# A post-norm decoder layer on eight cores: self-attention scores as f32 row-tile products, roots by Ln, Exp and one Newton round, cross-attention in 32 by 32 tiles

## The chip, the cores and the metric

The kernel runs on the eight cores of one Trainium2 chip. Each core has TensorE (PE: matrix products, with weight loads recorded apart as PEld), VectorE (DVE), ScalarE (ACT), GpSimd (POOL) and SyncE (SP, which issues the DMAs here). Products are written to PSUM, eight banks of 512 f32 columns by 128 partitions; everything else lies in SBUF. The cores share nothing: each takes 4 of 32 sequences and all the weights. The metric is the device time in microseconds of the slowest core.

## What is computed

One decoder layer on x, 32 sequences of 128 tokens by 256 features, with a context of the same shape. 16 heads of 16 features everywhere.

```python
def _L0_attn_ref(x, w_qkv, w_proj):
    qkv = x @ w_qkv.T                        # q, k, v by head
    q = _rms_norm(q); k = _rms_norm(k)       # t * rsqrt(mean(t*t) + eps), over 16 features
    attn = softmax(einsum('bhnd,bhmd->bhnm', q, k) * scale)
    y = einsum('bhnm,bhmd->bhnd', attn, v)
    Vn = v / maximum(norm(v), 1e-12)
    y = y - sum(y * Vn, -1, keepdims=True) * Vn
    return out @ w_proj.T                    # out is y with heads side by side
def _L0_xattn_ref(query, key, value, ...):   # all with biases
    # attention inside blocks of 8 tokens: token n sees the 8 context tokens of its block
    scores = einsum('bhnqd,bhnkd->bhnqk', q, k) / sqrt(dk)
    out = einsum('bhnqk,bhnkd->bhnqd', softmax(scores), v)
def _L0_ffn_ref(x, w_gate, w_up, w_down):    # int weights times 1/127, hidden size 768
    return (silu(x @ wg.T) * (x @ wu.T)) @ wd.T
x = _layernorm(x + attn(x)); x = _layernorm(x + xattn(x, ctx)); x = _layernorm(x + ffn(x))
```

## The kernel before

Every engine has one program, a list of calls written out by hand, and an engine works through its list strictly in that order. The argument t (0 to 3) is the sequence; p is a pair of sequences; waits are on named semaphores ahead of the instruction. So whatever waits holds up all that stands behind it on its engine. PSUM banks are handed out by small tables (QKV_BANK and so on), and a product that reuses a bank waits until its last reader is done.

**Self-attention.** `qkv(t)` gives the 768 columns of q, k and v with f32 products (L853 512 columns, L854 256). A product with two f32 operands shows as two records per call. ACT squares them (`square`, L295) and copies v out; DVE sums the squares by head (L561), and `roots` finds 1/sqrt by the integer trick and three Newton rounds (L572 to L590, thirteen small operations, the third call for sequences 2 and 3 together). `normalise` (L599) scales q and k. Then q and k are split into an f16 high and low part (`stack_hi` on ACT, L307; `k_lo` on DVE and `q_lo` on POOL, both L482), turned by 16 f16 transposes (`turn_stacks`, L873), copied out (`turned_q` DVE L613, `turned_k` ACT L314), and `scores(t, half)` (L890) makes eight f16 products of 64 rows into two banks; `exps(t, half)` (L323) reads them before the second half may be written. `weighted_values` (L914), `turn_yt` (L923), `remove_value` on DVE (L625 to L638), `turn_y` (L929), `proj` (L838), `residual1` (L665) with statistics, POOL's 1/sqrt of the variance (L489, L491) and `norm1` (L650) follow.

**Cross-attention.** `key(p)` and `value(p)` make keys by feature and values by token. Keys are then spread by eight DMAs from k_t_in into k_heads, 32 KB a partition, zero but for one head per 16 rows (POOL clears it, L533). Values go to DRAM and back by 2 and 16 DMAs into v_heads (DVE clears it, L747). `query(t)` is copied with its bias by DVE (`query_out`, L743). `cross_scores(t)` first writes the block mask (L1001, four products of 512 columns) and then eight f32 products of 256 columns, each for 32 tokens (L1007). `cross_max` (L674, L678) subtracts the maximum; `cross_exp` (L366); four f32 transposes (`turn_weights`, L1015); `weights_out` (L373); `cross_values` (L1026), 16 f32 products of 68 columns; `residual2` (L687 to L694).

**FFN.** `gate_up(u, m)` and `down(u, m)` for a pair u and a sixth m of the hidden units, with x and the hidden values split in a high and a low part. `weights_float` (L360) turns the integer weights to floats on ACT.

Of the kernel before, what the change touches and what calls it, by code (L numbers as in the profile page):

```python
# [14 lines left out]
ALU = mybir.AluOpType  # L15
ACT = mybir.ActivationFunctionType
# [20 lines left out]
NQ = H // QUAD  # L37
# [9 lines left out]
RSQRT_MAGIC = 0x5F3759DF  # L47
NEWTON = 12
ROOTS = ((0, 1), (1, 1), (2, 2))
YSTEPS = 5  # L50
WARM_COLS = 512
WARM_UPS = 8

QKV_BANK = (0, 6, 0, 6)
T_BANK = (2, 2, 0, 0)
S_BANK = 2
Y_BANK = (4, 6, 4, 2)
X_BANK = (5, 1, 5, 3)
KEY_BANK = (4, 5)
VALUE_BANK = (5, 7)  # L60
WARM_BANK = 1
X2_BANK = (0, 1, 5, 3)
GU_BANKS = (6, 7)
DOWN_BANK = (0, 1)


def decoder_layer(nc, x_feat, x_rows, ctx_feat, w_qkv, w_proj, w_q, w_kv, b_q, b_kv, w_gate, w_up, w_down, out):
    v_dram = nc.dram_tensor("v_scratch", [NT, P, H * XW], F32).ap()
# [22 lines left out]
    with ctx:  # L91
# [7 lines left out]
        bias_qk = place("bias_qk", [P, 2, C], F32)  # L99
        bias_v = place("bias_v", [P, D], F32)  # L100
        identf = place("identf", [P, P], F32)
        identh = place("identh", [P, P], F16)
        minus_half = place("minus_half", [P, 1], F32)
        off_block = place("off_block", [P, NG, GB, BLK], BF16)
# [4 lines left out]
        squares = place("squares", [P, 3 * D], F32)  # L109
        qk_n = place("qk_n", [P, 2, 2 * D], F32)  # L110
        q_stack = place("q_stack", [P, 2, H, 4, DH], F16)
        k_stack = place("k_stack", [P, 2, H, 4, DH], F16)
        q_t = place("q_t", [P, 2, H // 2, P], F16)
        k_t = place("k_t", [P, 2, H // 2, P], F16)
# [7 lines left out]
        sums = place("sums", [P, NT, 3 * H], F32)  # L122
        mean_sq = place("mean_sq", [P, NT, 2 * H], F32)
        rs_half = place("rs_half", [P, NT, 2 * H], I32)
        rs = [place(f"rs_{n}", [P, NT, 2 * H], F32) for n in range(4)]
        rs_sq = place("rs_sq", [P, NT, 2 * H], F32)
        rs_u = place("rs_u", [P, NT, 2 * H], F32)
        v_sq = place("v_sq", [P, NT, H], F32)
# [9 lines left out]
        k_t_in = place("k_t_in", [P, C, NT, P], F32)  # L138
        k_heads = place("k_heads", [P, C, NT, HC, P], F32)
        v_tok = place("v_tok", [P, NT, H, XW], F32)  # L140
        v_heads = place("v_heads", [P, NT, NG, QUAD, NQ, XW], F32)
        xq = place("xq", [P, 2, C, P], F32)
        x_max, x_inv = (place(name, [P, NT, H], F32) for name in ("x_max", "x_inv"))
        x_exp = place("x_exp", [P, 2, NQ, QUAD, G], F32)
        p_t = place("p_t", [P, 2, NQ, P], F32)

# [41 lines left out]
        def _(sp):  # L188
# [11 lines left out]
            def load_wqkv(c):  # L200
                sp.dma_start(wqkv[:, c, :], w_qkv[:, c, :]).then_inc(sem(f"wqkv{c}"), 16)
# [16 lines left out]
            def load_ffn(n):  # L218

                if n == 2:  # L220
                    sp.wait_ge(sem("qkv_done"), NT)
# [17 lines left out]
            def spread_values(t):  # L239

                if t == 0:
                    sp.wait_ge(sem("v_zero"), 1)
# [969 lines left out]
```

## Time and profile before

| | |
|---|---|
| median of three runs | 99.24 us (93.48, 99.24, 99.42) |
| the profiled execution | 93.16 us |
| its span on the slowest core (core 6) | 91.3 us |
| spans of the eight cores | 89.6 to 91.3 us |
| PE, DVE, ACT, POOL busy | 76.3, 69.5, 48.3, 27.5 us |
| products recorded | 784 |
| moved by DMA | 8.19 MB in 8153 packets |

The three runs lie in two groups, one at 93.48 and two near 99.3; the profiled execution belongs with the first. The span runs from the first to the last instruction of a core. Busy time of PE counts records that overlap, so it is no measure of how full the array is; the starts of its records are.

### The profile page before, as it was taken

How to read it: one execution, taken by the hardware profiler on the slowest of the kernel's cores; microseconds unless marked ns; L12 is line 12 of the kernel's file. 1: busy time of each engine (PE TensorE's matmuls, PEld its weight loads, DVE VectorE, ACT ScalarE, POOL GpSimd, SP SyncE). 2: the span in 40 equal slices, each digit the busy share in tenths (PEclk: the TensorE clock that was granted, in tenths of full speed). 3: DMA queues.
4: the chain of work that ended last, by engine and by line, in shares of the span. 5: the costliest groups of instructions: out<-in, count | busy, mean ns of one | idle time of the engine just before them, and what ended most of it. 6: DMA issues, size and time to landing. Idle time of an engine off the chain costs nothing.

```text
span 91.3 us, 2086 instructions; the slowest of 8 cores (89.6 to 91.3 us)
## 1 busy us (share of the span) xinstructions
PE 76.3 (84%) x784; PEld 55.7 (61%) x784; DVE 69.5 (76%) x182; ACT 48.3 (53%) x85; POOL 27.5 (30%) x48
## 2 busy tenths in 40 slices
PE   4959999947969959899999797979897999999400
PEld 1225578515557837576759464854677999999400
DVE  2950099989578969697598998978869997899860
ACT  5000431775495699975852345173699756655000
POOL 6999600422200361803500032530003300033060
PEclk9999999999999999999999999999999999999975
DMA  2899999820500065227765888000000000000302
GB/s 19 258 169 244 334 323 294 124 17 0 179 0 4 11 146 68 35 29 97 101 71 47 182 226 355 7 0 0 0 7 0 0 0 11 0 0 0 115 35 80
DMA packets 8153, 8.19 MB, mean 90 GB/s; under 512 B 3408, under 2 KB 7120, under 8 KB 8144
## 3 DMA queue, kind: packets, MB, share of 16 engines
q1 hardware_dynamic: 8144, 8.07, 38.3%
q8 instruction: 6, 0.10, 0.4%
q14 instruction: 3, 0.02, 0.1%
HBM read 6.46 MB, written 1.08 MB: 83 GB/s over the span
## 4 chain that ended last, share of the span: by engine, by line
PE 46%; DVE 23%; ACT 12%; issue 6%; DMA 5%; POOL 2%; POOLq 1%; SPq 0%
PE ps L838 18%; PE ps L1068 6%; PE ps L853 5%; DMA x_in<-in_x_feat 5%; DVE rs_u L587 3%; PE ps L1007 3%; DVE rs L590 2%; DVE st L643 2%; PE ps L854 2%; PE ps L873 2%; DVE sums L561 2%; DVE rs_sq L585 2%; ACT k_t L314 2%; ACT squares L295 2%; DVE qk_n L599 2%
## 5 line engine op out<-in xcount | busy, mean ns | idle before, releaser
L489 POOL TENSOR_SCALAR ve<-mv 128x1 f32<-128x1 f32 x12 | 2.8, 237 | 38.7 <-DVE mv L645 38.6
L853 PE MATMUL ps<-wqkv,x_in 128*128 128x512 f32 x16 | 9.7, 688 | 1.2 <-DMA x_in<-in_x_feat 1.1
L482 POOL TENSOR_TENSOR q_stack<-qk_n,q_stack 128x512 f16<-128x512 f32 x4 | 5.1, 1275 | 17.5 <-ACT q_stack L307 17.5
L295 ACT ACTIVATE squares<-ps 128x768 f32<-128x768 f32 x4 | 3.2, 811 | 11.5 <-PE ps L854 11.5
L561 DVE TENSOR_REDUCE sums<-squares 128x48 f32<-128x768 f32 x4 | 3.8, 948 | 7.1 <-ACT squares L295 7.1
L323 ACT ACTIVATE e<-ps 128x1024 f32<-128x1024 f32 x8 | 8.2, 1023 | 1.9 <-PE ps L890 1.7
L491 POOL TENSOR_TENSOR rstd<-ve,minus_half 128x1 f32<-128x1 f32 x12 | 7.0, 580 | 1.0
L650 DVE TENSOR_SCALAR x_tok<-x_tok,mv,rstd 128x256 f32<-128x256 f32 x12 | 5.1, 433 | 2.5 <-POOL rstd L491 2.4
L533 POOL MEMSET k_heads<- 128x8192 f32 x1 | 6.9, 6925 | 0.0
L838 PE MATMUL ps<-x_hi,wgate 128*128 128x256 f32 x24 | 6.7, 301 | 0.0
L387 ACT ACTIVATE silu<-ps 128x256 f32<-128x256 f32 x12 | 4.5, 383 | 3.9 <-PE ps L838 3.6
L838 PE MATMUL ps<-x_lo,wgate 128*128 128x256 f32 x24 | 6.2, 280 | 0.0
L838 PE MATMUL ps<-x_lo,wup 128*128 128x256 f32 x24 | 6.2, 280 | 0.0
L838 PE MATMUL ps<-x_hi,wup 128*128 128x256 f32 x24 | 6.1, 278 | 0.0
L854 PEld LDWEIGHTS ps<-wqkv,x_in 128*128 128x128 f32 x16 | 3.3, 208 | 4.5 <-issue 4.5
L1068 PE MATMUL ps<-wdown,hid_hi 128*128 128x256 f32 x24 | 5.8, 280 | 0.0
L1068 PE MATMUL ps<-wdown,hid_lo 128*128 128x256 f32 x24 | 5.8, 280 | 0.0
L710 DVE SCALAR_TENSOR_TENSOR hidden_f<-ps,silu 128x256 f32<-128x256 f32 x12 | 4.9, 418 | 1.2 <-ACT silu L387 0.8
L643 DVE BATCH_NORM_STATS2 st<-x_tok 128x6 f32<-128x256 f32 x12 | 5.1, 427 | 0.4
L398 ACT ACTIVATE hid_hi<-hidden_f 128x256 fp32r<-128x256 f32 x12 | 4.8, 416 | 1.1 <-DVE hidden_f L710 1.0
L717 DVE TENSOR_TENSOR hid_lo<-hidden_f,hid_hi 128x256 fp32r<-128x256 f32 x12 | 4.8, 417 | 0.5 <-ACT hid_hi L398 0.3
L854 PE MATMUL ps<-wqkv,x_in 128*128 128x256 f32 x16 | 5.2, 411 | 0.0
(103 smaller groups left out, 203.3 us busy)
## 6 DMA issues: line engine op xcount, KB each, us to landing
wqkv<-in_w_qkv SPq DMA_DIRECT2D x2, 384.0 KB, 5.2
raw<-in_w_gate SPq DMA_DIRECT2D x1, 768.0 KB, 9.3
raw<-in_w_up SPq DMA_DIRECT2D x1, 768.0 KB, 6.7
raw<-in_w_down SPq DMA_DIRECT2D x1, 768.0 KB, 8.1
v_scratch<-v_tok SPq DMA_DIRECT2D x2, 272.0 KB, 2.7
v_heads<-v_scratch SPq DMA_DIRECT2D x16, 34.0 KB, 2.8
x_in<-in_x_feat SPq DMA_DIRECT2D x4, 128.0 KB, 6.4
x_tok<-in_x_rows SPq DMA_DIRECT2D x4, 128.0 KB, 6.4
```

Of the source, the lines that this page charges most:

```text
L295: act.activation(squares[:, :], ps[:, b:b + 2, :].rearrange("p b n -> p (b n)")[:, 0:3 * D], ACT.Square, scale=SQUARE_SCALE).then_inc(sem( ...
L323: act.activation(e32[:, t % 2, half, :], ps[:, S_BANK:S_BANK + 2, :].rearrange("p b n -> p (b n)"), ACT.Exp, scale=SCORE_SCALE).then_inc(s ...
L482: return eng.tensor_tensor(stack[:, t % 2, :, lo, :], src, stack[:, t % 2, :, hi, :], ALU.subtract)
L491: pool.tensor_tensor(rstd[n - 1][:, t:t + 1], ve[n - 1][:, t:t + 1], minus_half[:, :], ALU.pow)\
L533: pool.memset(k_heads[:, :, :, :, :], 0.0).then_inc(sem("k_zero"), 1)
L561: dve.tensor_reduce(sums[:, t, :], heads(squares[:, :]), AX.X, ALU.add).then_inc(sem("sums"), 1)
L643: dve.bn_stats(st[n - 1][:, t, :], src).then_inc(sem(f"st{n}"), 1)
L650: return dve.tensor_scalar(x, x, mv[n - 1][:, t, 0:1], rstd[n - 1][:, t:t + 1], ALU.subtract, ALU.mult)
L838: i = pe.matmul(dst, lhs, rhs, start=n == 0, stop=n == len(parts) - 1)
L853: pe.matmul(ps[:, b, :], lhs, wqkv[:, c, 0:2 * D], start=first, stop=last)
L854: mm = pe.matmul(ps[:, b + 1, 0:D], lhs, wqkv[:, c, 2 * D:3 * D], start=first, stop=last)
L1068: i = pe.matmul(ps[:, DOWN_BANK[t], 0:D], part[:, m, t, :], wdown[:, m, :], start=m == 0 and part is hid_hi, stop=m == M - 1 and part is h ...
```

## The change

On self-attention, `qkv` is split into `qk(t)` and `vv(p)`. `first_root(t)` on ACT takes exp(-0.5 ln(mean + eps)) and `refine(t)` on DVE one Newton round of three operations (its factor of -2 per root goes into the 1/4 of the exponential's scale). The f16 parts are gone: four f32 transposes (`turn_qk`), one copy of the keys, and two copies of the queries with the odd or the even heads multiplied by 0 (`parity`), so that a strip of 32 rows holds two heads and one product of 32 rows by 256 columns gives both. `scores(t)` makes eight of these into four banks, and `exps` reads two banks each.

On cross-attention, k_heads, v_heads and the DRAM buffer are gone, with their clears and 26 DMAs. `key_out` writes keys twice, with parity. `cross_scores` takes strips of 32 rows and blocks of 32 tokens: 16 mask products of 128 columns and 32 f32 products of 64 columns. The scores less their maximum are turned by DVE in blocks of 32 by 32 (`turn_scores`), `cross_exp` writes the weights from there, and `cross_values` is 64 f32 products of 32 rows, 32 tokens and 17 columns. The value bias is added by POOL to x1 after it has been turned (`add_value_bias`); `query_out` and `value_out` move from DVE to ACT. There are 11 warm-up products instead of 8, the loads stand in another order, banks and the order of all lists are new.

```diff
-ROOTS = ((0, 1), (1, 1), (2, 2))
+REFINE = 3
-WARM_UPS = 8
+WARM_UPS = 11
...
+            def first_root(t):
...
+                act.activation(log_ms[:, t, :], sums[:, t, :], ACT.Ln, bias=eps[:, :]).then_inc(sem("log_ms"), 1)
+                act.wait_ge(sem("log_ms"), t + 1)
+                act.activation(rs0[:, t, :], log_ms[:, t, :], ACT.Exp, scale=-0.5).then_inc(sem("first_root"), 1)
...
+                for n in range(2):
+                    act.activation(q_m[:, t % 2, :, n, :], ps[:, T_BANK[t], 0:D].rearrange("p (c t) -> p c t", c=C),
+                                   ACT.Copy, scale=parity[:, n:n + 1]).then_inc(sem("q_out"), 1)
...
+            def refine(t):
...
+                dve.tensor_tensor(rs_sq[:, t, :], rs0[:, t, :], rs0[:, t, :], ALU.mult).then_inc(sem("norm"), 1)
...
+            def turn_scores(t):
...
+                dve.transpose(x_turn[:, t % 2, :, :].rearrange("p h k -> p (h k)"),
+                              x_less[:, t % 2, :, :].rearrange("p h k -> p (h k)")).then_inc(sem("x_less_turned"), 1)
...
+                for c in range(C):
+                    for s in range(P // VW):
+                        rows = slice(VW * s, VW * (s + 1))
+                        i = pe.matmul(ps[:, S_BANK + s, c * D:(c + 1) * D], k_f[rows, t % 2, c, :],
+                                      q_m[rows, t % 2, c, :, :], start=True, stop=True)
...
+                for c in range(C):
                     for g in range(NG):
...
+                        for s in range(STRIPS):
+                            rows = slice(VW * s, VW * (s + 1))
+                            i = pe.matmul(ps[toks, XS_BANK + s, 2 * c * G:2 * (c + 1) * G], xq[rows, t % 2, c, toks],
+                                          k_m[rows, c, :, t, toks], start=False, stop=c == C - 1)
...
+                for h in range(H):
...
                     for g in range(NG):
...
+                        i = pe.matmul(ps[toks, X_BANK[t], h * XW:(h + 1) * XW], p_t[toks, t % 2, at, :],
+                                      v_tok[toks, t, h, :], start=True, stop=True)
```

How the order moves, at three places. First PE from its first products to the first scores; before:

```order
L853 MATMUL ps<-wqkv,x_in 128x512
L854 MATMUL ps<-wqkv,x_in 128x256
L838 MATMUL ps<-ctx_in,wxkv 128x256 x4
L838 MATMUL ps<-wxkv,ctx_in 128x256 x4
L853 MATMUL ps<-wqkv,x_in 128x512
L854 MATMUL ps<-wqkv,x_in 128x256
L853 MATMUL ps<-wqkv,x_in 128x512
L854 MATMUL ps<-wqkv,x_in 128x256
L873 MATMUL ps<-identh,q_stack 128x128 x8
L873 MATMUL ps<-identh,k_stack 128x128 x8
```

and after, where L851 is `qk`, L840 `vv` and then `key`, L876 `turn_qk`, L888 `scores`:

```order
L1069 MATMUL ps<-zeros 128x512 x11
L851 MATMUL ps<-wqkv,x_in 128x512 x4
L840 MATMUL ps<-wqkv,x_in 128x256 x4
L876 MATMUL ps<-identf,qk_n 128x128 x4
L840 MATMUL ps<-ctx_in,wxkv 128x256 x4
L851 MATMUL ps<-wqkv,x_in 128x512 x2
L876 MATMUL ps<-identf,qk_n 128x128 x4
L888 MATMUL ps<-q_m,k_f 128x256 x8
```

The first turn now stands behind two `qk` and one `vv`, ahead of `key(0)`, and `value(0)` has gone far back.

Second DVE's start. Before, from the first sums to the first normalised q and k (the rs rows repeat three times):

```order
L561 TENSOR_REDUCE sums<-squares 128x48
L572 TENSOR_SCALAR mean_sq<-sums 128x32
L573 TENSOR_SCALAR v_sq<-sums 128x16
L576 TENSOR_SCALAR rs_half<-mean_sq 128x32
L579 RECIPROCAL v_inv<-v_sq 128x16
L581 TENSOR_SCALAR rs_81<-rs_half 128x32
L585 TENSOR_TENSOR rs_sq<-rs_81 128x32
L587 SCALAR_TENSOR_TENSOR rs_u<-rs_sq,mean_sq 128x32
L590 SCALAR_TENSOR_TENSOR rs_82<-rs_u,rs_81 128x32
```

and after, the same stretch whole:

```order
L593 TENSOR_REDUCE sums<-squares 128x32
L610 TENSOR_TENSOR rs_sq<-rs_82 128x32
L612 SCALAR_TENSOR_TENSOR rs_u<-sums,rs_sq 128x32
L615 SCALAR_TENSOR_TENSOR rs<-rs_u,rs_82 128x32
L623 TENSOR_TENSOR qk_n<-ps,rs 128x512
```

Normalising follows the three operations at once, where before the sums of the next sequence stood ahead of it.

Third DVE on the cross-attention of sequences 2 and 3, around `norm2` of sequences 0 and 1; before:

```order
L743 TENSOR_TENSOR xq<-ps,bias_qk 128x256
L650 TENSOR_SCALAR x_tok<-x_tok,mv_95,rstd_101 128x256 x2
L743 TENSOR_TENSOR xq<-ps,bias_qk 128x256
L674 TENSOR_REDUCE x_max<-ps 128x16
L678 TENSOR_TENSOR x_exp<-ps,x_max 128x4x4x32
L701 TENSOR_TENSOR x_lo<-ps,x_hi 128x2x128 x2
```

and after:

```order
L686 TENSOR_REDUCE x_max<-ps 128x16
L691 TENSOR_TENSOR x_less<-ps,x_max 128x512
L662 TENSOR_SCALAR x_tok<-x_tok,mv_94,rstd_100 128x256
L700 STREAM_TRANSPOSE x_turn<-x_less 128x512
L662 TENSOR_SCALAR x_tok<-x_tok,mv_94,rstd_100 128x256
L686 TENSOR_REDUCE x_max<-ps 128x16
L691 TENSOR_TENSOR x_less<-ps,x_max 128x512
L720 TENSOR_TENSOR x_lo<-ps,x_hi 128x2x128 x2
L700 STREAM_TRANSPOSE x_turn<-x_less 128x512
```

The two copies of the queries have left DVE and a transpose per sequence has come.

## Rows read from the trace of the kernel before

**Rows 1.** Cores: us from first to last instruction, mean granted TensorE clock

```profile
core 6: 91.3 us, clock 0.981
```

**Rows 2.** Busy us by stretch: length, then PE, PEld, DVE, ACT, POOL, clock, DMA

```profile
6.00:45.90 39.90, 35.74 (x316) 24.36 (x316) 28.59 (x81) 24.73 (x38) 14.16 (x13) 1.00 0.53 118
45.90:65.00 19.10, 16.98 (x247) 11.29 (x246) 17.07 (x45) 8.44 (x15) 3.31 (x8) 1.00 0.44 105
...
69.60:85.50 15.90, 15.90 (x140) 15.61 (x132) 13.83 (x40) 9.60 (x24) 2.61 (x7) 1.00 0.01 2
```

**Rows 3.** Chain that ended last, its start: start us, us, what

```profile
5.97 2.08 PE ps L853 x2
...
10.49 0.82 ACT squares L295
...
14.78 0.19 DVE rs L590
...
15.75 0.68 DVE qk_n L599
...
21.07 1.05 PE ps L873 x16
```

**Rows 4.** Timeline of PE, warm-ups and qkv(1): start us, us, engine, line, operation, count

```profile
1.24 3.59 PE L1086 MATMUL ps<-zeros 128*128 128x512 f16 x8 [1.24 <-DVE zeros L746]
...
10.29 1.02 PE L853 MATMUL ps<-wqkv,x_in 128*128 128x512 f32 x2
```

**Rows 5.** Timeline of ACT: exponential (0, 1), two back to back, the table load

```profile
28.30 1.02 ACT L323 ACTIVATE e<-ps 128x1024 f32<-128x1024 f32 x1 [0.77 <-PE ps L890]
...
44.11 0.60 ACT L331 ACTIVATE yt<-ps 128x512 f32<-128x512 f32 x1 [0.22 <-PE ps L914]
44.61 1.02 ACT L323 ACTIVATE e<-ps 128x1024 f32<-128x1024 f32 x1
...
66.51 1.28 ACT L387 ACT_TABLE_LOAD   x1
```

**Rows 6.** Timeline of DVE: start of remove_value(2)

```profile
45.93 0.41 DVE L625 TENSOR_TENSOR y_tmp<-ps,v_unit 128x256 f32<-128x256 f32 x1
```

**Rows 7.** Timeline of PE, cross-attention and FFN

```profile
46.10 0.40 PE L890 MATMUL ps<-q_t,k_t 64*128 64x128 f16 x8
46.43 0.40 PE L1001 MATMUL ps<-own_block,off_block 128*32 128x512 bf16 x4
46.66 1.04 PE L1007 MATMUL ps<-k_heads,xq 128*32 128x256 f32 x16
...
55.23 0.68 PE L1026 MATMUL ps<-v_heads,p_t 128*32 128x68 f32 x32
55.85 0.66 PE L1015 MATMUL ps<-identf,x_exp 128*128 128x128 f32 x4
...
64.97 0.36 PE L838 MATMUL ps<-x_hi,wgate 128*128 128x256 f32 x1
...
75.33 0.29 PE L838 MATMUL ps<-x_hi,wgate 128*128 128x256 f32 x1
...
85.34 0.28 PE L1068 MATMUL ps<-wdown,hid_lo 128*128 128x256 f32 x1
```

**Rows 8.** Groups by line and shape: busy us, mean ns, idle before

```profile
L678 DVE TENSOR_TENSOR x_exp<-ps,x_max 128x512 f32<-128x512 f32 x4 | 2.8, 692 | 0.1
...
L331 ACT ACTIVATE yt<-ps 128x512 f32<-128x512 f32 x4 | 2.4, 596 | 1.2 <-PE ps L914 1.2
...
L352 ACT ACTIVATE k_t_in<-ps,bias_qk 128x256 f32<-128x256 f32 x4 | 1.7, 496 | 0.0
...
L743 DVE TENSOR_TENSOR xq<-ps,bias_qk 128x256 f32<-128x256 f32 x4 | 1.7, 415 | 0.4 <-PE ps L838 0.4
L338 ACT ACTIVATE yf<-ps 128x256 f32<-128x256 f32 x4 | 1.6, 393 | 4.0 <-PE ps L929 4.0
```

More of the change, by code:

```diff
@@ L36 @@
 QUAD = 4
-NQ = H // QUAD
+STRIPS = P // VW
 XW = DH + 1
@@ L399, in hidden_top @@
                     .then_inc(sem("hid_hi"), 1)
+            act.preload_act_table_set("natural_log_exp_and_others")
             square(0)
+            first_root(0)
             square(1)
-            stack_hi(0)
-            weights_float(0)
-            square(2)
-            stack_hi(1)
-            turned_k(0)
-            square(3)
-            exps(0, 0)
-            key_out(0)
-            exps(0, 1)
-            stack_hi(2)
-            turned_k(1)
+            v_out(0)
+            first_root(1)
+            square_v(0)
+            query_feat(0)
+            key_feat(0)
+            key_out(0)
+            square(2)
+            query_feat(1)
+            first_root(2)
+            exps(0, 0)
+            key_feat(1)
+            exps(0, 1)
+            square(3)
+            v_out(1)
+            square_v(1)
             yt_out(0)
+            query_feat(2)
+            key_feat(2)
             exps(1, 0)
-            stack_hi(3)
             exps(1, 1)
-            turned_k(2)
+            first_root(3)
             yt_out(1)
-            key_out(1)
-            y_feat(0)
-            exps(2, 0)
-            turned_k(3)
-            y_feat(1)
-            exps(2, 1)
-            x1_feat(0)
+            value_out(0)
+            exps(2, 0)
+            y_feat(0)
+            exps(2, 1)
+            query_feat(3)
+            key_feat(3)
+            y_feat(1)
+            key_out(1)
             yt_out(2)
@@ L429, in _ @@
             exps(3, 1)
+            value_out(1)
+            yt_out(3)
+            x1_feat(0)
+            y_feat(2)
+            query_out(0)
             x1_feat(1)
-            yt_out(3)
-            y_feat(2)
+            query_out(1)
+            y_feat(3)
             cross_exp(0)
-            y_feat(3)
-            weights_out(0)
+            weights_float(0)
+            x1_feat(2)
             cross_exp(1)
-            weights_out(1)
-            x1_feat(2)
+            query_out(2)
+            weights_float(1)
             x1_feat(3)
-            weights_float(1)
+            query_out(3)
+            cross_exp(2)
             x2_feat(0)
             x2_feat(1)
-            cross_exp(2)
-            weights_out(2)
+            weights_float(2)
             cross_exp(3)
```

681 lines of the change are left out of this document (314 added, 367 removed).

## The prediction, made before the changed kernel had run

> **What bounds the kernel now.** I read the spans of the cores first (core 6, 91.3 us [rows 1]), then the chain that ended last, then the busy time by stretch and the timelines of PE, DVE and ACT between the chain's turning points. The profiled execution took 93.16 us, 1.9 more than its span; the sums below are made against it. It belongs with the run of 93.48, not with the median of 99.24, which is 6.5% above it.
>
> The span falls into four stretches.
> - To 6.0 us PE warms up and waits for x.
> - 6.0 to 45.9: self-attention, up to the start of `remove_value(2)` on DVE [rows 6]. No engine is full: PE's records cover 35.7 of 39.9 us, DVE's 28.6, ACT's 24.7 [rows 2]. The chain shows why. `qkv(0)` begins at 5.97, its squares at 10.49, the third Newton round ends at 14.97, q and k are normalised at 16.43, and only at 21.07 are they turned [rows 3]. PE meanwhile does work that isn't urgent. The second exponential of sequence 0 ends at 29.32 [rows 5].
> - 45.9 to 65.0: cross-attention. DVE is busy 17.07 of 19.1 us, PE's records cover 16.98 [rows 2]: both near full, DVE the fuller, since PE's records overlap.
> - 65.0 on: the FFN. PE's records cover 15.90 of 15.90 [rows 2], the first `gate_up` at 64.97, `gate_up(1, 0)` at 75.33, the last product at 85.34 [rows 7]; residual, norm and store take the rest, 5.9.
>
> **The change, part by part.**
>
> *First scores.* `qkv(0)` took from 5.97 to 10.49 because its first records ran at half rate: two of 512 columns took 2.08 us at 5.97, 1.02 at 10.29 [rows 3, 4]. The warm-ups, at 3.59 us for 8 of 512 columns [rows 4], run at some 1.2 GHz too, the lower level, although the granted clock reads 1.00. Eleven take 4.9 us and close the gap that stood between them and the first product. Then `qk(0)`, four records of 512 columns, takes 1.7 us (late rate) to 3.5 (early rate); I take 2.2, done at 8.2 instead of 10.49.
>
> Then to normalised q and k: square of 512 columns 0.5 (0.60 less the 0.1 by which back-to-back ACT operations overlap, 44.11 and 44.61 [rows 5, 8]), sums 0.6, logarithm and exponential of 32 columns, which no row shows. Their bounds are DVE's 0.19 for 32 columns [rows 3] and a 256-column ACT copy's 0.39 [rows 8]; I take 0.22 each. Three DVE operations at 0.22, normalising 0.6, handovers 0.25: 3.1 us, against 5.9 before (10.49 to 16.43). So q and k of sequence 0 stand at 11.3.
>
> Now ACT's list sets the pace. Between the first square and the end of `exps(0, 1)` it holds three squares 1.5, three `first_root` 1.35, `v_out` and `square_v` 1.0, two `query_feat` at 0.86 (two 256-column copies with a scale from memory, priced like the 0.50 with a bias from memory [rows 8] less overlap), two `key_feat` 0.6, `key_out(0)` 1.75, two exponentials 1.84: 9.8 us. With 2.0 of waits, for sums(0) and for `vv(0)`, it is done at 8.2 + 11.8 = 20.0, against 29.3: minus 9.3.
>
> From there to `remove_value(2)`: before 16.6 us (29.3 to 45.9). After, ACT must do `square(3)`, `v_out`, `square_v`, three `yt_out` and `value_out(0)` 3.5, two each of `query_feat`, `key_feat` and `y_feat` 2.9, `key_out(1)` 1.75, four exponentials 3.7, one `first_root` 0.45: 12.3, plus 1.2 of waits. Then `turn_yt(2)` behind `proj(1)` 0.75, and `residual1(1)` ahead on DVE 1.05: 15.3. PE's own work up to there (`qk` 6.9, `vv` 3.4, turns 1.8, keys and one `value` 5.2, four `scores` 3.6, and the rest) is near 28 us from 6.0, so it ends about 34 and isn't the bound by itself. `remove_value(2)` would start at 35.3. A walk through lists leaves out small waits; I add 1.7 and take 37.0: **minus 8.9**.
>
> *scores.* Eight f16 products take 0.33 us a half (46.10 to 46.43 [rows 7]), 0.67 a sequence. After, eight f32 products of 256 columns in 16 records. Four products of the same width in four column tiles take a quarter of the time: 16 records from 46.66 in 1.04 [rows 7]. If strips of rows do the same it is 0.9; if their four loads of 128 columns go one after the other, the nearest row is a record with such a load, 0.11 to 0.17 (four turns in 0.66 [rows 7]), 16 times that is 1.8 to 2.6. I take 0.9. The turns fall from 1.05 [rows 3] to about 0.5. Together nil; at the upper bound 1 to 1.7 us a sequence, half of it hidden behind ACT.
>
> *Cross-attention, 45.9 to 65.0.* On DVE four `query_out` of 0.415 [rows 8] go, 1.4 with overlap; three transposes of 512 columns come before `x2_rest(1)`. Their nearest row is the subtraction over 512 columns, 0.69 [rows 8], 0.6 back to back; bounds 0.3 and 1.4. Plus 1.8, minus 1.4: 19.4 instead of 19.0. DMAs and clears here are hidden now and save nothing. On PE `turn_weights` (0.5) goes, masks and scores (0.23 and 1.0 [rows 7]) become 16 + 64 small records, `cross_values` (32 records in 0.61, 55.23 to 55.85) 128 of 17 columns. A quarter of the columns in four tiles may cost from a quarter of 19 ns to all of 19 ns a record: 0.6 to 2.4 us. I take 9 ns, 1.1 for `cross_values` and 0.7 for scores with masks. PE then has no more work than before, and DVE still covers it. `gate_up(0, 0)` is at 37.0 + 19.4 = 56.4: **plus 0.4**.
>
> *To `gate_up(1, 0)`.* 10.4 us now (64.97 to 75.33 [rows 7]). Two `turn_weights` with their copies and waits go, `weights_float(2)` moves ahead; but ACT loads a table twice (1.28 each [rows 5]), by itself and once by hand ahead of `hidden_top(0, 3)`, and DVE still owes `residual2(2)` and `(3)`. I take 9.7: **minus 0.7**. The rest, 10.1 and 5.9, stays.
>
> *POOL.* `add_value_bias(1)` to `(3)` stand ahead of `rstd2(0)`, and `(3)` waits for `turn_x1(3)`. DVE has `cross_max(2)` to do meanwhile (1.3 us); without that cover it costs 1.
>
> Sum: span 91.3 - 8.9 + 0.4 - 0.7 = 82.1; with 1.9, **84.0 us**, 10% under the profiled execution.
>
> **Rivals.**
> - *ACT holds the front.* ACT gets 9 us more of small work in self-attention, and every miss in its list delays all. For it: 24.7 us busy before becomes nearly 30 in 31. Against: the walk charges it already. Five more us of waits give 89.
> - *Small records don't shrink.* Price each at 25 ns: 4 x 208 x 25 ns = 20.8 us against my 7.2, so 13.6 more on PE; 5 of it fits beside DVE: 84.0 + 8.6 = 92.6. Against: 32 records in 0.61 us, 19 ns [rows 7]. The Trainium skill, TensorE: Matmul & The Clock Gate, "Wait — 56ns, not 53.3ns?", says that start-to-start never drops below about 25 ns however few the columns. By that rule the time would be this rival's; the trace disagrees already for column tiles, at 19 ns.
> - *Slower: the strips don't run side by side.* `cross_values` writes four row strips to one bank. If its 128 records queue, each at the price of a whole round of four 68-column records (0.61 us over 8 rounds, 76 ns), it takes 9.7 us a sequence, 34 more in all, less 5 beside DVE: 113 us. It decides from some 36 ns a record, where PE's extra work of 14 us eats the gain. For it: no row has row strips of 32. Against: the 64-row products, eight in 0.33 us, are two strips side by side [rows 7], to two banks. The Trainium skill, TensorEngine Tiling (Array Packing), "Gotcha 1: PSUM Pressure", says that different row tiles cannot access the same bank simultaneously. By that rule this case is real; no row shows it.
> - *More gain.* Early clock full rate (0.5) and none of the 1.7 for small waits, less idle on DVE in cross-attention (up to 2): 80.
>
> **How the numbers follow.** Forecast 0.62 (81 to 88 us), ACT in front 0.14 (88 to 91), small records 0.10 (91 to 95), slower 0.06, more gain 0.08. The range 80 to 91 leaves out 0.16; it also takes in executions of the median's kind, 84.0 x 1.065 = 89.5. Measurement tells 2% from no change: 91.3 to 95.0 is the same. Faster: 0.62 + 0.14 + 0.08 + a little of the fourth, 0.86; same 0.08, slower 0.06.
>
> **What would show it.** Right: qk_n(0) near 11.3, `exps(0, 1)` done near 20, `remove_value(2)` near 37, `gate_up(0, 0)` near 56.4, `gate_up(1, 0)` 9.7 later; transposes near 0.65; `cross_values` near 1.1; DVE about 90% busy in cross-attention. Wrong: PE starts of L888 or of `cross_values` more than 20 ns apart on average, ACT idle in front, POOL's rstd as the releaser of `norm2(0)`.

## The result, and the profile after

The changed kernel is slower. On the chip of the times above it took 102.36 us (101.61 to 102.97, four runs) where the kernel before took 92.16 to 99.42: 1.105 times as long, interval 1.084 to 1.127. On another chip the same kernel took 96.1 against 92.7, 1.038 (1.033 to 1.044). In some executions of either kernel two or more cores have a lower granted clock from early on (0.8125 where a trace shows it) and take longer: the 1.105 sets executions of the change with that on all eight cores against ones of the kernel before without it, the 1.038 has it on neither side, and "undisturbed" below means a core or an execution without it. The forecast was 84.0, with 0.86 on faster and 0.06 on slower.

The profiled execution took 101.61 us. The spans and granted clocks of its cores (against [rows 1]):

```profile
core 0: 99.5 us, clock 0.780
core 1: 98.5 us, clock 0.787
core 2: 93.5 us, clock 0.893
core 3: 93.8 us, clock 0.890
```

Two things are mixed here. Six cores ran at a granted clock of 0.8125 from 5 to 11 us after their start on; their spans are 98.2 to 99.5. Cores 2 and 3 stayed at 1.00 up to 53 us. All eight then had a stretch at 0.5, which is the 1.2 GHz level. On the other chip no core showed 0.8125 in the profiled execution, and all had the 0.5. Core 2 comes first, since it shows what the change does without the 0.8125. Its busy time by stretch (length; PE, PEld, DVE, ACT and POOL; clock; DMA), to be held against [rows 2]:

```profile
6.00:36.90 30.90, 29.45 (x257) 20.33 (x256) 16.96 (x45) 23.13 (x49) 3.23 (x6) 1.00 0.59 168
36.90:53.10 16.20, 13.77 (x451) 11.37 (x449) 13.91 (x35) 8.79 (x19) 4.43 (x9) 1.00 0.02 4
53.10:65.00 11.90, 9.28 (x351) 7.59 (x353) 7.58 (x16) 5.02 (x9) 2.42 (x5) 0.50 0.02 4
65.00:70.10 5.10, 5.10 (x121) 4.84 (x117) 2.57 (x7) 2.71 (x6) 0.79 (x2) 0.50 0.01 3
70.10:88.00 17.90, 17.05 (x187) 16.25 (x179) 13.53 (x40) 9.19 (x24) 1.89 (x5) 1.00 0.03 8
```

The cross-attention was one stretch of 19.10 us with DVE busy 17.07. Now it is the second and third rows together, 28.1 us (they begin 1.1 us ahead of `remove_value(2)`), with DVE busy 21.5 and PE 23.1. Neither engine is full. The third row is wholly at 0.50. In the page of the slowest core, the groups of the small products and the instruction queue:

```profile
L1024 PE MATMUL ps<-v_tok,p_t 32*32 32x17 f32 x512 | 7.1, 196 | 1.6 <-issue 1.6
L1024 PEld LDWEIGHTS ps<-v_tok,p_t 32*32 32x32 f32 x512 | 6.4, 131 | 3.1 <-issue 2.9
...
L1010 PE MATMUL ps<-k_m,xq 32*32 32x64 f32 x256 | 4.5, 259 | 1.9 <-issue 1.9
```

```profile
q8 instruction: 10, 0.16, 0.6%
```

The same row in the page of the kernel before:

```profile
q8 instruction: 6, 0.10, 0.4%
```

These rows give packets, MB and share. "issue" is time in which an engine waited for nothing that the profile shows. L1024 is `cross_values`, L1010 the products of `cross_scores`. Instructions come to an engine by DMA, in packets of 16384 bytes on queue 8: six before, ten now. The page of the kernel before counts 2086 instructions, that of after 3193.

The front on core 2, ACT's second exponential and DVE's start of `remove_value(2)` (before: [rows 5, 6]):

```profile
21.00 1.03 ACT L320 ACTIVATE e<-ps 128x1024 f32<-128x1024 f32 x1
```

```profile
10.74 0.69 DVE L623 TENSOR_TENSOR qk_n<-ps,rs 128x512 f32<-128x512 f32 x1
...
37.98 0.42 DVE L637 TENSOR_TENSOR y_tmp<-ps,v_unit 128x256 f32<-128x256 f32 x1 [0.33 <-issue]
...
45.94 0.70 DVE L700 STREAM_TRANSPOSE x_turn<-x_less 128x512 f32<-128x512 f32 x1
...
54.89 0.26 DVE L707 RECIPROCAL x_inv<-ps 128x16 f32<-128x16 f32 x1 [1.69 <-PE ps L1024]
```

Up to 37.98 this is the forecast's timetable. The last row is where it leaves it: DVE, which was to cover PE, waits 1.69 us for `cross_values(1)`. PE at that place (before: [rows 7]):

```profile
48.32 0.89 PE L1024 MATMUL ps<-v_tok,p_t 32*32 32x17 f32 x84
50.36 0.55 PE L1024 MATMUL ps<-v_tok,p_t 32*32 32x17 f32 x44 [1.14 <-issue]
50.84 1.16 PE L840 MATMUL ps<-x1f,wxq 128*128 128x128 f32 x8
51.93 0.83 PE L1024 MATMUL ps<-v_tok,p_t 32*32 32x17 f32 x76
53.91 0.93 PE L1024 MATMUL ps<-v_tok,p_t 32*32 32x17 f32 x52 [1.15 <-issue]
...
57.60 2.08 PE L840 MATMUL ps<-x1f,wxq 128*128 128x128 f32 x8
...
65.20 0.58 PE L840 MATMUL ps<-x_hi,wgate 128*128 128x256 f32 x1
```

84 records run in 0.89 us, then PE stands still for 1.14 us in the middle of one call, although the call waits for nothing behind its first product. The same after 76 records of the next call. In the trace these stops lie behind the 1211th, 1467th and 1723rd instruction of PE, 256 apart, and on queue 8 a packet of 16384 bytes, 0.9 to 1.3 us long, begins at 47.62, 51.46 and 55.03; PE goes on 2.74, 2.45 and 2.20 us after these starts. On all cores of this run and of a0_again below, PE goes on 2.2 to 2.8 us after the start of the latest packet at the borders behind the 1211th, 1467th, 1723rd and 1979th instruction. A packet is 256 instructions, if all have one length. A product of f32 operands is two weight loads and two products, four instructions, so the 64 products of one `cross_values` are one packet. PE runs through them faster than the next is there. The two `query` rows, 1.16 us at clock 1.00 and 2.08 at 0.5, show what the lower clock costs an ordinary product. In this kernel the first `gate_up` waits for all that, at 65.20.

### The profile page after: what moved, and what is told of

The parts are those of the page before. It is cut to its first block, busy times and chain, and to the rows that moved or that the text cites. A ratio compares the mean times of both kernels' runs of the same rounds, so it can differ in the third digit from the quotient of the medians.

```text
span 99.5 us, 3193 instructions; the slowest of 8 cores (93.5 to 99.5 us)
## 1 busy us (share of the span) xinstructions
PE 87.6 (88%) x1347; PEld 68.9 (69%) x1347; DVE 57.0 (57%) x149; ACT 50.3 (51%) x104; POOL 19.3 (19%) x62
## 4 chain that ended last, share of the span: by engine, by line
PE 87%; issue 5%; DVE 3%; ACT 1%; POOLq 1%; POOL 0%
PE ps L840 37%; PE ps L851 9%; PE ps L1024 7%; PE ps L1060 6%; PE ps L888 5%; PE ps L915 5%; PE ps L1069 5%; PE ps L1010 4%; PE ps L924 2%; PE ps L876 2%; PE ps L1032 2%; PE ps L946 1%; PE ps L1001 1%; PE ps L930 1%; DVE st L655 1%
## 5 line engine op out<-in xcount | busy, mean ns | idle before, releaser
L851 PE MATMUL ps<-wqkv,x_in 128*128 128x512 f32 x16 | 8.9, 696 | 0.0
L593 DVE TENSOR_REDUCE sums<-squares 128x32 f32<-128x512 f32 x4 | 2.7, 684 | 10.4 <-ACT squares L268 10.4
L1024 PE MATMUL ps<-v_tok,p_t 32*32 32x17 f32 x512 | 7.1, 196 | 1.6 <-issue 1.6
L1024 PEld LDWEIGHTS ps<-v_tok,p_t 32*32 32x32 f32 x512 | 6.4, 131 | 3.1 <-issue 2.9
L840 PE MATMUL ps<-x_hi,wgate 128*128 128x256 f32 x24 | 7.9, 344 | 0.0
L520 POOL TENSOR_TENSOR v_unit<-v_one,v_inv 128x256 f32<-128x256 f32 x4 | 2.5, 623 | 27.5 <-DVE v_inv L604 14.7
L840 PE MATMUL ps<-x_hi,wup 128*128 128x256 f32 x24 | 7.4, 322 | 0.0
L840 PE MATMUL ps<-x_lo,wgate 128*128 128x256 f32 x24 | 7.4, 322 | 0.0
L840 PE MATMUL ps<-x_lo,wup 128*128 128x256 f32 x24 | 7.4, 322 | 0.0
L351 ACT ACTIVATE xq<-ps,bias_qk 128x128 f32<-128x128 f32 x8 | 2.5, 363 | 8.2 <-PE ps L840 8.2
L851 PEld LDWEIGHTS ps<-wqkv,x_in 128*128 128x128 f32 x16 | 3.6, 233 | 3.8 <-issue 3.2
L1010 PE MATMUL ps<-k_m,xq 32*32 32x64 f32 x256 | 4.5, 259 | 1.9 <-issue 1.9
L840 PE MATMUL ps<-x1f,wxq 128*128 128x128 f32 x32 | 6.0, 348 | 0.0
L1069 PE MATMUL ps<-zeros 128*128 128x512 f16 x11 | 4.9, 632 | 1.2 <-DVE zeros L755 1.2
L840 PEld LDWEIGHTS ps<-x_hi,wgate 128*128 128x128 f32 x24 | 5.6, 235 | 0.1
```

The source lines that it names most:

```text
L840: i = pe.matmul(dst, lhs, rhs, start=n == 0, stop=n == len(parts) - 1)
L851: i = pe.matmul(ps[:, QK_BANK[t], :], x_in[:, t, c, :], wqkv[:, c, 0:2 * D], start=c == 0, stop=c == C - 1)
L1010: i = pe.matmul(ps[toks, XS_BANK + s, 2 * c * G:2 * (c + 1) * G], xq[rows, t % 2, c, toks], k_m[rows, c, :, t, toks], start=False, stop=c ...
L1024: i = pe.matmul(ps[toks, X_BANK[t], h * XW:(h + 1) * XW], p_t[toks, t % 2, at, :], v_tok[toks, t, h, :], start=True, stop=True)
L1069: pe.matmul(ps[:, WARM_BANK, 0:WARM_COLS], zeros[:, 0:P], zeros[:, :], start=True, stop=True)
```

## Experiments

The kernels ran in four groups, each on a chip of its own and beside the kernel before: a0_again to a3_quarter (before 92.5 to 93.0 us), b_many to e_split (92.3 to 93.5, median 93.1), g_front to i_both16 (92.1 and 93.2), j_floats to l_front2 (92.3 to 93.4). Where a ratio is missing, there is no interval for it.

### The change again, and what its products cost

**a0_again** is the changed kernel, unaltered, on another chip.

> The changed kernel unaltered, as the yardstick for the other three. In its first profile the granted clock fell to 0.5 for 13.7 to 17.1 us in the middle of cross-attention on every core, and stood at 0.8125 before that on six of eight; two cores at 1.00 before it ended at 93.5 us, the others at 98 to 99.5. Theory 1 (the clock makes the loss): every execution shows the fall to 0.5 at 50 to 62 us, and about 102 us. Theory 2 (the fall is an accident of that execution): executions without it, near 93 us or less.

96.1 us, 1.038 (1.033 to 1.044), spans 91.2 to 94.0. Seven cores had 17.1 us at 0.5, core 4 only 6.8, and core 4 was the shortest. Core 1 against core 4, from `remove_value(2)` to the first `gate_up`: 38.36 to 66.11 (27.8 us) and 37.84 to 63.38 (25.5). So 10 us more at 0.5 cost 2.2 us there, and 25.5 us stay with the clock at 1.00 nearly throughout.

**a1_warm8** takes the three extra warm-ups away.

```diff
-WARM_UPS = 11
+WARM_UPS = 8
```

> Eight warm-up products instead of eleven, as in the kernel before, which leaves a gap of about 1 us before the first product. If PE's unbroken work from 1.2 us on brings the 0.8125 clock, it goes or comes later, and the time is up to 5 us less. If it is the load of f32 products at large, no change within 0.5 us: the start of the first product is set by the landing of x at 5.9 us either way.

1.050 (1.041 to 1.059), 0.5 for 13.7 to 20.5 us: the three warm-ups are worth about a microsecond at most, as the intervals of the two ratios still meet, and the clock falls to 0.5 without them. On the 0.8125 this says nothing, since the profiled executions of a0_again and of this run don't show it.

**a3_quarter** leaves three quarters of the `cross_values` products out; the 16 that stay are four times as wide, so three heads in four get the weights of another head.

```diff
-                for h in range(H):
...
+                for h in range(0, H, QUAD):
                     for g in range(NG):
...
-                        i = pe.matmul(ps[toks, X_BANK[t], h * XW:(h + 1) * XW], p_t[toks, t % 2, at, :],
-                                      v_tok[toks, t, h, :], start=True, stop=True)
+                        i = pe.matmul(ps[toks, X_BANK[t], h * XW:(h + QUAD) * XW], p_t[toks, t % 2, h, :],
+                                      v_tok[toks, t, h:h + QUAD, :], start=True, stop=True)
```

> cross_values in 16 products of 68 columns, 32 rows and 32 tokens each instead of 64 of 17 columns; each gives four heads' columns from one head's weights, so the attention of three heads in four is left wrong. Records of that function fall from 512 to 128. If the cost of cross_values lies in the number of records (1.9 us at 0.8125 plus stops of 1.1 us inside a call, against 0.61 before): 4 to 8 us less. If the fall to 0.5 comes from small products it may stay, as array use is the same, and the gain is 2 to 4 us.

87.64 us, 8.5 less than the change beside it. Seven cores had no stretch at 0.5 ahead of the end. On core 1 `remove_value(2)` begins at 36.90, the first `gate_up` 21.3 us later; a call now has no stop:

```profile
47.14 0.68 PE L1021 MATMUL ps<-v_tok,p_t 32*32 32x68 f32 x32
49.74 0.68 PE L1021 MATMUL ps<-v_tok,p_t 32*32 32x68 f32 x32 [0.67 <-ACT p_t L385]
```

Its cross-attention on that core as a stretch (length; PE, PEld, DVE, ACT and POOL, as above) has DVE busy 20.06 of 21.30 us, so DVE is nearly full there:

```profile
36.90:58.20 21.30, 16.54 (x513) 13.05 (x511) 20.06 (x47) 11.91 (x24) 6.81 (x13) 1.00 0.01 4
```

**b_many** puts the many products into the kernel before, with all 128 rows and without any 32 by 32 tile.

```diff
-                        i = pe.matmul(ps[rows, X_BANK[t], n * QUAD * XW:(n + 1) * QUAD * XW], p_t[:, t % 2, n, rows],
-                                      v_heads[:, t, g, :, n, :], start=True, stop=True)
+                        for q in range(QUAD):
+                            i = pe.matmul(ps[rows, X_BANK[t], (n * QUAD + q) * XW:(n * QUAD + q + 1) * XW],
+                                          p_t[:, t % 2, n, rows], v_heads[:, t, g, q, n, :], start=True, stop=True)
```

> The kernel before, with cross_values in 64 products of 17 columns a sequence instead of 16 of 68: the same result, 128 records a call instead of 32, everything else as it was. Theory 1 (the number of records costs, through stops of PE between stretches of 128 products): the kernel before gets slower by 3 to 6 us, PE stands still for about 1.1 us inside the calls, and the clock may fall. Theory 2 (the loss is special to 32-row tiles or to the new order): at most 1 us, since 128 records at 8 to 15 ns take 1.0 to 1.9 us against 0.6.

102.33 us in its one undisturbed execution, 9.2 more than before. The clock stayed at 1.00 on six cores up to the last few microseconds, on the two others but for 3.4 us. So the number of products costs at full clock too, and more than the change does in all (3.4 us at the 1.038). Core 3:

```profile
54.27 2.73 PE L1027 MATMUL ps<-v_heads,p_t 128*32 128x17 f32 x128
58.27 0.70 PE L1027 MATMUL ps<-v_heads,p_t 128*32 128x17 f32 x23
59.68 2.55 PE L1027 MATMUL ps<-v_heads,p_t 128*32 128x17 f32 x87 [0.71 <-issue]
```

A call that took 0.61 us takes 2.7 without any stop. Here a record costs 21 ns, in the 32 by 32 tiles of the change 11 (0.89 us for 84, its first and last included). 2.1 us more in each of four calls are nearly the whole loss, so the price is another one than in the change. The stops of the first theory hardly came: five cores have none, three have one of 0.5 to 0.9 us from start to start. PE takes 2.7 us for 256 instructions here, as long as a packet takes to be of use, and that fits.

**d_wide** keeps all 64 products of the change and gives each 68 columns, so that four heads' columns come from one head's weights.

```diff
-                        i = pe.matmul(ps[toks, X_BANK[t], h * XW:(h + 1) * XW], p_t[toks, t % 2, at, :],
-                                      v_tok[toks, t, h, :], start=True, stop=True)
+                        h0 = h - h % QUAD
+                        i = pe.matmul(ps[toks, X_BANK[t], h0 * XW:(h0 + QUAD) * XW], p_t[toks, t % 2, at, :],
+                                      v_tok[toks, t, h0:h0 + QUAD, :], start=True, stop=True)
```

> The changed kernel with cross_values in 64 products a sequence still, but of 68 columns each (four heads' columns from one head's weights, overwriting each other: values wrong). Records 512 as in the changed kernel, the array four times as busy in them: a call takes 1.9 us instead of 1.1. Theory 1a (the clock falls because the small products leave the array idle): the stretch at 0.5 goes and the time is no longer, or up to 3 us less. Theory 1b (the stops and records cost by themselves): 0 to 3 us more.

94.91 us (1.02 of before), spans 89.8 to 92.8, mean clocks 0.94 to 1.00. On core 2 from `remove_value(2)` to `gate_up` 26.5 us. The time at 0.5 has gone (four cores had none, four had 3.4 to 6.8 us), four times the columns have come, and the stops are still there, shorter by what a call now takes longer:

```profile
45.83 1.03 PE L840 MATMUL ps<-wproj,yf 128*128 128x256 f32 x4
46.79 1.49 PE L1025 MATMUL ps<-v_tok,p_t 32*32 32x68 f32 x84
48.83 0.90 PE L1025 MATMUL ps<-v_tok,p_t 32*32 32x68 f32 x44 [0.54 <-issue]
```

84 records and a stop are 2.04 us here and 2.04 in the change (46.79 to 48.83, 48.32 to 50.36). On the cores with the clock at 1.00 in the first call it is 1.5 to 2.0 us here and 1.3 to 2.0 in the change. That is what waiting for a packet looks like: up to the stop wider products cost next to nothing, since the packet isn't there sooner. Behind it they do (44 records in 0.90 us instead of 0.55). The time is 1.2 us below the change's (on another chip), with the clock as in theory 1a and the stops as in 1b.

### Attempts to keep the clock or to spread the products

**a2_fill** adds eight products on the full array (128 rows, 256 f32 columns) among the small ones.

```diff
+            def fill(bank, n):
+                for i in range(n):
+                    pe.matmul(ps[:, bank, 256:512], identf[:, :], wxkv[:, 0, 0:256], start=True, stop=True)
...
+            fill(X_BANK[0], 2)
             cross_scores(1)
```

> Eight unused full-array f32 products of 256 columns (3.4 us of PE time at full clock, some of it in PE's waits) between the small ones of cross-attention. Theory 1 (the small 32 by 32 products leave the array too idle, and the clock falls to 0.5): the stretch at 0.5 goes or is shorter than 10 us, and the time falls by 3 to 7 us although work was added. Theory 3 (PE's own work is the bound and the clock a bystander): slower by 2 to 4 us.

The lower clock came later (at 62 to 69 us) and for 6.8 to 10.2 us instead of 17.1, so what runs ahead of the fall does move it. The time didn't gain: the undisturbed cores' spans were 93.5 to 95.1 (cores 2 and 3 ran at 0.8125), and the fastest execution took 97.40 us, 1.3 more than the change. Of theory 1 the clock came true and the gain did not.

**e_split** cuts each `cross_values` in two halves with `proj`, `query` or `gate_up` between them.

```diff
-            proj(3)
-            cross_values(0)
-            query(2)
-            cross_values(1)
+            cross_values(0, 0)
+            proj(3)
+            cross_values(0, 1)
+            cross_values(1, 0)
+            query(2)
+            cross_values(1, 1)
```

> The changed kernel with each call of cross_values cut in two halves and a proj, a query or a gate_up put between or around them; nothing else moves. Theory 1 (a stop comes when PE runs through 128 products faster than the next ones are fetched): the stops inside the calls shrink from 1.1 us, 2 to 4 us less. If the stops are tied to the tile form, they stay and the time is the same within 1 us.

98.14 us, 1.054 of before where the change has 1.038. Behind the 1211th and the 1979th instruction the stops stayed on all cores, 0.7 to 2.0 us from start to start. Behind the 1467th, with a `query` put in ahead, there is none on six cores, whose clock was at 0.5 by then, and one of 0.4 us on the two that still had 1.00 (0.85 to 1.6 on the undisturbed cores of the change, at either clock); behind the 1723rd three cores have none. So a few wide products between, perhaps together with the lower clock, let the packets catch up in places. The time is a miss all the same: from `remove_value(2)` to `gate_up(0, 0)` it takes 26.1 to 28.1 us, as in the change, and from there to `gate_up(1, 0)` 14.0 to 15.3 instead of 11.3 to 12.2, since what stood behind the halves came later; 0.5 lasted 13.7 to 23.9 us.

**c_f16** gives values and weights in f16, which halves the records of `cross_values`: an f16 product is one load and one product.

```diff
-        v_tok = place("v_tok", [P, NT, H, XW], F32)
+        v_tok = place("v_tok", [P, NT, H, XW], F16)
...
-        p_t = place("p_t", [P, 2, H, G], F32)
+        p_t = place("p_t", [P, 2, H, G], F16)
```

> The changed kernel with the cross weights and values kept in f16, so that each product of cross_values is one record instead of two: 256 instead of 512, same tiles, same 64 calls. Theory 1 (records): most of what the quarter-count kernel gained, 5 to 8 us less than the changed kernel, and no or one stop inside the calls. If the stops follow the count of calls or the tile form: under 2 us.

0.989 (0.982 to 0.997): against 1.038 that is over 4 us less than the change, a little under the 5 to 8 expected, and within 2% of the kernel before. On core 2 the first two calls run without a stop, in 0.64 us; one of 0.28 us in `cross_scores` and one in the third call stay. Seven cores still had 10 to 14 us at 0.5.

### One part at a time

**g_front** has the new front with the cross-attention of before behind it, spreads, masks, DRAM buffer and all.

```diff
-                            i = pe.matmul(ps[toks, XS_BANK + s, 2 * c * G:2 * (c + 1) * G], xq[rows, t % 2, c, toks],
-                                          k_m[rows, c, :, t, toks], start=False, stop=c == C - 1)
+                        i = pe.matmul(ps[rows, X_BANK[t], c * D:(c + 1) * D], xq[:, t % 2, c, rows],
+                                      k_heads[:, c, t, :, rows], start=False, stop=c == C - 1)
...
+            turn_weights(0)
             cross_values(0)
```

> The changed kernel with the cross-attention of before put back (keys and values spread by DMA, four masks of 512 columns, 8 score products of 256 columns, four transposes on PE, 16 value products of 68 columns; the value bias still added by POOL). Self-attention, loads ahead of it and the FFN are those of the change. Theory (the front gains its 8 to 9 us, the cross-attention gives it back by the number of its products and by the clock that falls to 0.5 behind it): remove_value(2) starts at 37 to 38.5, no stretch at 0.5 of over 4 us, span 83 to 86, time 85 to 88, a ratio near 0.94 to before. Rival (the whole new order, the FFN's start or the front itself costs the gain, whichever cross-attention stands there): 91 us or more. Rival (the spreading DMAs were hidden only because the front was slow): PE or DVE waits for v_heads or k_heads ahead of cross_scores(0), 88 to 91.

Undisturbed cores 86.0 to 89.2, best execution 90.95. `remove_value(2)` at 35.46 on core 1, 1.5 us ahead of the earliest that was expected; `gate_up(0, 0)` at 58.59, 23.1 us later and not 19.0. The theory has the front right and the time wrong, and the time lies just under the first rival's. ACT shows one cause on the way:

```profile
49.59 1.49 ACT L418 ACTIVATE wgate<-raw 128x1536 fp32r<-128x1536 int32 x1
51.29 0.63 ACT L393 ACTIVATE xq<-ps,bias_qk 128x128 f32<-128x128 f32 x2 [0.21 <-PE ps L867]
51.81 1.48 ACT L418 ACTIVATE wup<-raw 128x1536 fp32r<-128x1536 int32 x1
53.18 0.38 ACT L384 ACTIVATE x1f<-ps 128x256 f32<-128x256 f32 x1
```

Two conversions of weights stand ahead of the copy of x1 for sequence 3, and PE is idle 2.11 us for it. Before the change the first of them stood in self-attention.

**l_front2** moves them to where ACT is idle; **j_floats** does the same to the changed kernel.

```diff
             x1_feat(1)
+            weights_float(0)
             query_out(1)
...
             query_out(3)
+            weights_float(1)
```

> The changed front with the cross-attention of before, and the two conversions moved as beside it. In the first such run the front gained as it should (remove_value(2) at 35.5) but gate_up(0, 0) came 23.1 us later instead of 19.0, with PE idle 2.1 us on the x1 copy behind the conversions. Theory: that wait goes, gate_up(0, 0) near 57, spans 84.5 to 87 at clock 1.00, time 87 to 89, ratio to before near 0.96. Rival (the chain of x1, query, scores and transposes of sequence 2 takes 22 us by itself once the front no longer overlaps with it): gate_up(0, 0) stays near 58.5, 90 to 91 us.

> The changed kernel with two ACT calls moved: weights_float(0) from behind cross_exp(0) to behind x1_feat(1), where ACT is idle 1.6 us, and weights_float(1) from behind query_out(2) to behind query_out(3). Before the change weights_float(0) (1.48 us) stood far in front, in self-attention; the change has it in the cross-attention, where x1_feat(2) waits behind it. Theory (the two conversions are a third, smaller part of the lost gain): x1_feat(2) 1.2 us earlier, time 0 to 1.5 us below the change's, ratio to before near 1.03. Rival (the stops of PE and the lower clock set the pace there, ACT's lateness is hidden behind them): no difference, 1.038.

l_front2: seven cores 84.5 to 86.8, `gate_up(0, 0)` on core 2 at 57.14, 21.3 us behind `remove_value(2)`, on the six others 21.5 to 23.1. DVE is far from full here, and waits for PE's scores 1.5 us on core 2 and 3.3 on core 4:

```profile
35.90:57.10 21.20, 18.55 (x252) 12.90 (x252) 17.46 (x43) 12.19 (x26) 6.85 (x14) 1.00 0.46 127
```

The kernel's time is 90.32, since core 1 fell to 0.5 for 3.4 us at 45.2 and took 88.6. With clock 1.00 throughout, the new front behind the old cross-attention is some 4 to 5 us shorter than the kernel before (89.6 to 91.3 [rows 1] and the table). j_floats: 96.16, the change's own time; there the stops and the clock hide ACT's lateness, as the rival had it.

**h_roots** puts only Ln, Exp and one Newton round into the kernel before.

```diff
-NEWTON = 12
+NEWTON = 3
...
+                act.activation(log_ms[:, t:t + k, :], sums[:, t:t + k, 0:2 * H], ACT.Ln, bias=eps[:, :])\
...
+                act.activation(rs[0][:, t:t + k, :], log_ms[:, t:t + k, :], ACT.Exp, scale=-0.5).then_inc(sem("first_root"), 1)
```

> The kernel before with one part of the change alone: the roots by Ln and Exp on ACT and one Newton round of three operations on DVE. Theory (the front is a chain whose first link is q and k of sequence 0): qk_n(0) starts some 1.5 us earlier than 15.75, and 1 to 2 of it reach remove_value(2), time 1 to 2 us below before (ratio 0.98 to 0.99); most of the 9 us comes from the f32 strips, the turned order and the qk/vv split, not from the roots. Rival (the roots are the gain): 3 us or more. Rival (PE's list of before is full anyway): no difference.

0.994 (0.980 to 1.008), which can't be told from no change; spans 88.4 to 90.1. Measured from a core's first product, `remove_value(2)` comes at 37.6 to 38.7 us instead of 39.1 to 40.0: the roots give some 1.4 us of the front's gain, by difference the strips, the turns and the new lists the rest, which no run takes apart.

### A version that beats both

**i_both16** has queries and keys of the cross-attention in f16 as well (`xq` and `k_m`), **k_best** that and the two conversions moved.

```diff
-        k_m = place("k_m", [P, C, 2, NT, P], F32)
+        k_m = place("k_m", [P, C, 2, NT, P], F16)
...
-        xq = place("xq", [P, 2, C, P], F32)
+        xq = place("xq", [P, 2, C, P], F16)
```

> The changed kernel with queries, keys, weights and values of the cross-attention in f16: cross_scores 32 records a sequence instead of 64, cross_values 64 instead of 128, so 384 records fewer than the change has, and rounded operands. Theory (records and their supply cost the gain): at or below the variant with f16 values alone (ratio 0.989), by 0.3 to 1.5 us, 89.5 to 91.5 us, with shorter stretches at 0.5. Rival (the clock falls whatever the records, because small products do not keep it up): 0.5 for 13 to 17 us still, and the same time as with f16 values alone, 91.5 to 92.

> All operands of the cross-attention in f16 and weights_float(0) and (1) moved as in the run beside it. Theory: with the records halved PE has no stop in the cross-attention, so the move of the conversions shows in full: 1 us less than with f16 operands alone (cores at clock 1.00 had spans of 84.1 to 86.5), 83 to 85.5 at clock 1.00, gate_up(0, 0) near 56.5 instead of 57.6. Rival (DVE sets the end of the cross-attention): no difference to f16 alone.

k_best: 88.1 and 89.02 us, 0.953 (0.941 to 0.964) of before, on all cores 84.7 to 86.9 although each had 10.2 to 13.7 us at 0.5. `gate_up(0, 0)` on core 1 is 20.7 us behind `remove_value(2)`. i_both16 gave no clear comparison (1.018, 0.991 to 1.045, half of its cores at 0.8125); its undisturbed cores, 84.1 to 86.5, are no longer than k_best's, and both take 20.7 to 20.9 us from `remove_value(2)` to `gate_up(0, 0)`, so here the move showed nothing, as the rival of k_best had it. The reason is DVE, busy 19.81 of 20.60 us on core 1 of k_best:

```profile
37.70:58.30 20.60, 16.20 (x479) 12.64 (x478) 19.81 (x47) 11.17 (x24) 6.79 (x13) 0.85 0.02 4
```

PE has no stop at any border of 256 instructions in the cross-attention: it reaches each of them 3.3 us or more after the start of the latest packet. And 6 of these 20.6 us ran at 0.5, with the stretch still only 0.8 us longer than DVE's work in it.

## Why the prediction was wrong

**The front: right.** qk_n(0) at 10.74 (11.3 forecast), `exps(0, 1)` done at 22.0 (20.0), `remove_value(2)` at 37.98 (37.0). Half of the 2 us by which the walk through ACT's list missed were given back by the 1.7 that it allowed for small waits, and that was luck. Counted from each core's first product, undisturbed cores take 31.6 to 32.8 us to `remove_value(2)`, before 39.1 to 40.0: some 7.3 us gained of the 8.9. The warm-ups, the cost of the roots (0.32 and 0.23 for 0.22 each), `scores` (16 records in 1.15 us for 0.9) and the transposes (0.70 for 0.65) were near. The rival "ACT holds the front" did not come: on core 2 the front was not late enough to matter.

**The cross-attention: wrong.** The step that failed is "I take 9 ns, 1.1 for `cross_values` and 0.7 for scores with masks. PE then has no more work than before, and DVE still covers it", with its plus 0.4. It took 27.2 us from `remove_value(2)` to `gate_up(0, 0)` instead of 19.4, so 7.8 too much. The runs split this, by differences of cores at a known clock:

- 19.4 to 21.3: DVE's own work. The forecast added 0.4 us to its 17.07 of [rows 2]; a3_quarter, which has no stop in `cross_values` and the clock at 1.00, has DVE busy 20.06 of 21.3 us. By its rows four subtractions of 0.69 us stand in the stretch instead of three, five scalings of a norm (L662, before L650) instead of four, and three operations took 0.94, 0.93 and 0.68 us where their like before took 0.40 to 0.43; why they did is open. k_best ends in the same place, 20.7 us with DVE busy 19.81. With the old cross-attention (l_front2, 21.3 to 23.1) the length has another reason, the waits for PE's scores. The moved conversions of weights cost 1.8 us there (g_front less l_front2) and nothing in the new one (i_both16 and k_best).
- 21.3 to 25.5: the number of products (a0_again's core 4 less a3_quarter, the same columns in four times as many). The price of a record that I took was right: 84 starts in 0.72 us are 8.7 ns each. What was missing are the stops, 0.75, 0.88, 1.46 and 1.48 us on that core, 4.6 in all. That is more than the 4.2, so part of them fell into time that PE would have waited anyway; and no run takes the stops away and leaves the records, so how much of the 4.2 is theirs alone isn't measured.
- 25.5 to 27.8: the clock at 0.5 (core 1 less core 4 of a0_again).

**The FFN.** `gate_up(1, 0)` came 12.0 us behind `gate_up(0, 0)` instead of 9.7. Of this 5 us ran at 0.5, and the last `cross_values` lies in it. At full clock it took 10.1 in a3_quarter and 11.35 in l_front2, so of the 0.7 us that I took off 10.4 at most 0.2 was there. From there to the last product 10.2, as said.

**The clock at 0.8125** on six of eight cores made 99.5 out of 93.5 in the same execution. Nothing in the rows of before could tell it. On the next chip it was absent from the profiled execution of the change but not from all others, and the kernel before has executions with mean clocks of 0.83 to 0.86 on some cores. What brings it stays open.

**The rivals.** "Small records don't shrink" gave 92.6; it did not happen, and the time on the other chip, 96.1, is above it for another reason. The Trainium skill, TensorE: Matmul & The Clock Gate, "Wait — 56ns, not 53.3ns?", has a floor of about 25 ns from start to start. The traces disagree: 84 records in 0.89 us in 32 by 32 tiles, 21 ns a record in b_many.

"The strips don't run side by side" did not happen either. The forecast's place for slower was `cross_values`, and it was, but for another reason: four strips wrote one bank at 11 ns a record. The row of d_wide says it more clearly, since 17 columns take little time in any case: four records of 256 columns on the full array take 1.03 us, by which 68 columns would take some 68 ns one after the other (an estimate), and 84 of them took 1.49 us, 18 ns each. The Trainium skill, TensorEngine Tiling (Array Packing), "Gotcha 1: PSUM Pressure", says that different row tiles cannot access the same bank simultaneously; here they did, each writing other partitions of the bank. My sign for wrong, starts more than 20 ns apart on average, is met only with the stops: 128 records from 48.32 to 50.91 are 20 ns each, those from 51.93 to 54.84 are 23.

The chance of 0.06 on slower was too small because the only slower case had one mechanism, the array's. What fed the array was not priced: the count of instructions stood in the two programs, 563 more products with as many loads; the packets, six against ten, came with the trace.

## What to carry to other kernels

Count instructions per microsecond as well as columns. Where PE is through 256 of them in less than the 2.2 to 2.8 us that the next packet took to be of use here, it stops, and what smaller tiles save goes into the stops; at 2.7 us for 256 (b_many) five cores of eight had none. With f32 operands each product counts four, with f16 two; halving them in `cross_values` did more here (over 4 us) than anything done to order or width with the result kept right. And when an engine is to cover another, list its operations in the new stretch one by one: DVE had 3.0 us more there than before, where the forecast had added 0.4.

## What was not expected of the hardware

- PE stops of 0.3 to 1.5 us (0.34 in d_wide, 1.48 in a0_again) within the small products, at positions 256 instructions apart, each with a fetch of 16384 bytes, 0.9 to 1.3 us, ahead of it. The Trainium skill, Advanced Engine Details and Errata, "ISA Cache", has lines of 16 KB, 256 instructions; the positions of the stops in the trace agree.
- The granted clock fell to 0.5 in the change on all eight cores, from 52.7 to 61.8 us on and for 13.7 to 17.1 us. It stayed there for 3.4 to 13.7 us with f16 values, absent or short with 68 columns for each product in the same tiles, and absent on most cores in b_many, on 128 rows. Stretches of 3.4 us came with the old cross-attention as well (l_front2, core 1, at 45.2). What PE did ahead of the long ones is `cross_scores` and `cross_values` in small tiles, with their stops; what of it brings the fall was not settled. The stops are not needed for it: k_best has none and 10.2 to 13.7 us at 0.5.
- The clock reads 1.00 in the first microseconds while products of 512 columns run at half rate: two records took 2.08 us at 5.97 and 1.02 at 10.29 in the kernel before [rows 3, 4].
